# Row numbers of a sorted block of edges: turned increments on TensorE in place of three sums on VectorE

## The chip, the core and the metric

The kernel runs on one core of a Trainium2 chip. The metric is the time of one execution on the device in microseconds (us). Five engines work side by side, each with its own instruction queue: TensorE (PE in the rows; PEld is its weight load), VectorE (DVE), ScalarE (ACT), GpSimd (POOL) and SyncE (SP). They wait for one another by semaphores only.

## The reference

A graph layer with four attention heads, over 12,500 nodes of 256 features and 200,000 edges that are given sorted by `dst`, followed by a residual sum and a layer norm. With `row` = `src` and `col` = `dst` of the edges:

```python
def head(w1, bb1, w2, bb2, a1, aab1, a2, aab2):
    feats = jnp.maximum(x @ w1 + bb1, 0.0) @ w2 + bb2
    x_cat = jnp.concatenate([feats[row], feats[col], elem[:, None]], axis=1)
    hid = jnp.maximum(x_cat @ a1 + aab1, 0.0)
    e1 = (hid @ a2 + aab2)[:, 0]
    e1 = jax.nn.leaky_relu(e1, negative_slope=0.2)
    w = jnp.exp(e1 - jnp.max(e1))
    pooled = jax.ops.segment_sum(w[:, None] * feats[col], row, num_segments=n)
    row_sum = jax.ops.segment_sum(w, row, num_segments=n) + 1e-10
    return pooled / row_sum[:, None]
h = jax.vmap(head)(W1, b1, W2, b2, A1, ab1, A2, ab2)
x = _layernorm(x + jnp.transpose(h, (1, 0, 2)).reshape(n, -1), axis=-1)
```

The sums run over the edges of one `row`, and the edges come in the order of `col`. So the kernel first brings them into the order of the windows of 125 nodes that `row` falls in (`W` = 100 windows).

## The kernel before, in words

The program has four stages: a short preparation (to some 165 us) that counts the edges of each window and works out tables; the sort loop (to some 1380 us); the main loop over 1664 tiles of 128 sorted edges (to some 4510 us); and the end with the residual sum and the norm. The change touches the preparation and the sort loop, and one counter at the end.

The sort loop works on 100 blocks (`BLOCKS`) of 2000 edges, four blocks (`PER`) to a round; the feature and attention tables of the nodes (the `hidden`, `feats`, `p_product`, `q_product` products) are made beside it, one group of 500 nodes a round. Each block is cut into four quarters (`j`). The order of the work on each engine is written out by hand, in `group` of each engine, as a software pipeline over the blocks: in the step of block `b`, TensorE counts block `b` (`prefix`, L822), places block `b-2` (`place`, L833) and turns the rows of block `b-3` (`turn_rows`).

A sorted record table in memory, `sorted_rows`, has rows of 16 edges (a chunk). A block's edges fall into at most `KC_MAX` = 320 chunks of its own count, and those of each window lie together. The block adds its chunks to `sorted_rows` by indirect DMA, and needs for each of its chunks the row number there. For chunk `k` of a block that is `k` plus the sum of those increments of the block whose window begins at or before `k`. The table `steps` has, for each of the 100 blocks on one partition, 101 thresholds (the block's chunk at which each window begins) and 101 increments.

The steps of a block's row numbers, as the program has them:

- TensorE, `turn_rows` (L837, second quarter): turns the block's chunks, three products (L843), and spreads the block's 202 numbers of `steps` to all 128 partitions, three products of 202 columns against a one-hot row (L846; `step_p` holds the numbers split into three bf16 parts). It waits for ScalarE's copy of the sums and, by `s_row_f`, for the row sums of the block before.
- ScalarE, `take_rows` (third quarter): copies thresholds, increments and chunks from PSUM to `rows_out` (L1082, L1083).
- VectorE, `row_ids` (L1443, fourth quarter, behind the picks and ahead of the quarter's `chunks`): three sums (L1449), one for each 128 chunks (`k`), that compare the 101 thresholds with the chunk's number on each partition, multiply by the increments and add up; then the sum plus the chunk's number as an integer (L1454).
- GpSimd, `scatter` (L688): three indirect DMAs (L694) that add the block's chunks to `sorted_rows`.

The other work of VectorE in the loop is `pick` (L1403), `split` (L1412 to L1418), `slots` (L1424, L1428), `chunks` (L1438) and `p_sum` (L1461). GpSimd has beside the scatters `split_p`, four steps (L705, L707, L710, L712) for each of the four parts of a round; its order is written out at L714.

Of the kernel before, what the change touches and what calls it, by code (L numbers as in the profile page):

```python
# [22 lines left out]
ALU = mybir.AluOpType  # L23
# [3 lines left out]
BF16 = mybir.dt.bfloat16  # L27
# [3 lines left out]
def gnn_layer(nc, x, src, dst, weight, W1, b1, W2, b2, A1, ab1, A2, ab2, out):  # L31
# [13 lines left out]
    CH = 4  # L45
# [5 lines left out]
    KB = [128, 128, 64]  # L51
    CHUNK_AT = KC_MAX // 2
# [38 lines left out]
    with ctx:  # L91
# [117 lines left out]
        rows_out = carve_z(2 * (2 * (W + 1) + 3 * SF)).rearrange("p (b n) -> p b n", b=2)  # L209
        step_out = carve_z(3 * (W + 1)).rearrange("p (k n) -> p k n", k=3)  # L210
# [3 lines left out]
        iota_k = carve_z(KC_MAX // 2).bitcast(BF16)  # L214
# [17 lines left out]
        step_p = carve_z(3 * (W + 1)).bitcast(BF16).rearrange("p (u n) -> p u n", u=3)  # L232
# [43 lines left out]
        s_turned = sem("s_turned")  # L276
        s_rows = sem("s_rows")
# [16 lines left out]
        s_passed_c = sem("s_passed_c")  # L294
# [323 lines left out]
        def _(pool):  # L618
# [9 lines left out]
            pool.iota(iota_k, [[1, KC_MAX]], base=-(KC_MAX // 2), channel_multiplier=0, allow_small_or_imprecise_dtypes=True).then_inc(s_const, 1)  # L628
# [59 lines left out]
            def scatter(g, b):  # L688
                h = g * PER + (b - 3)
                pool.wait_ge(s_row_i, h + 1)  # L690
                since(pool, s_scat, h * 48)
                pool.sem_inc(s_passed, 1)
                for k in range(3):
                    pool.indirect_dma_start(  # L694
                        out=sorted_rows, out_offset=bass.IndirectOffsetOnAxis(ap=row_i[0:KB[k], (b - 3) % 2, k:k + 1], axis=0),
                        in_=rows_out[0:KB[k], (b - 3) % 2, 2 * (W + 1) + k * SF:2 * (W + 1) + (k + 1) * SF], in_offset=None, compute_op=ALU.add).then_inc(s_scat, 16)
# [88 lines left out]
        def _(pe):  # L785
# [24 lines left out]
            pe.matmul(psum[:, 1, 0:W], ones_f[0:BLOCKS, :], count_c[0:BLOCKS, (CB - 1) * P:(CB - 1) * P + W], start=True, stop=True).then_inc(s_fold_mm, 1)  # L810
            pe.wait_ge(s_tables, 1)
# [25 lines left out]
            def turn_rows(g, b):  # L837

                h = g * PER + (b - 3)
                pe.wait_ge(s_sum_ev, h + 1)  # L840
                since(pe, s_row_f, h)
                for k in range(3):
                    pe.matmul(psum[0:KB[k], 4, 2 * (W + 1) + k * SF:2 * (W + 1) + (k + 1) * SF], chunk_t[0:SF, k * P:k * P + KB[k]], ident_b[0:SF, 0:SF], start=True, stop=True)  # L843
                own = ident_b[0:BLOCKS, bass.ds(h, 1)].to_broadcast([BLOCKS, P])
                for u in range(3):
                    mm = pe.matmul(psum[:, 4, 0:2 * (W + 1)], own, step_p[0:BLOCKS, u, :], start=(u == 0), stop=(u == 2))  # L846
                mm.then_inc(s_turned, 1)
# [185 lines left out]
        def _(act):  # L1033
# [42 lines left out]
            def take_rows(g, b):  # L1076

                h, r = g * PER + (b - 3), (b - 3) % 2
                act.wait_ge(s_turned, h + 1)
                since(act, s_scat, h * 48 - 48)  # L1080
                full = 2 * (W + 1) + 2 * SF
                act.activation(rows_out[:, r, 0:full], psum[:, 4, 0:full], ACT.Copy)  # L1082
                act.activation(rows_out[0:KB[2], r, full:], psum[0:KB[2], 4, full:full + SF], ACT.Copy).then_inc(s_rows, 1)  # L1083
# [169 lines left out]
        def _(dve):  # L1253
# [120 lines left out]
            dve.tensor_copy(step_p[B, 0, :], steps[B, :]).then_inc(s_base, 1)  # L1374
            dve.wait_ge(s_base, 23)
            dve.tensor_tensor(steps[B, :], steps[B, :], step_p[B, 0, :], ALU.subtract).then_inc(s_base, 1)
            dve.wait_ge(s_base, 24)
            dve.tensor_copy(step_p[B, 1, :], steps[B, :]).then_inc(s_base, 1)
            dve.wait_ge(s_base, 25)
            dve.tensor_tensor(step_p[B, 2, :], steps[B, :], step_p[B, 1, :], ALU.subtract).then_inc(s_base, 1)  # L1380
# [52 lines left out]
            def chunks(g, b, j):  # L1433
# [6 lines left out]
                                  iota_k[0:EP, :].rearrange("p (k u) -> p k u", u=2).unsqueeze(1).to_broadcast([EP, CH, KC_MAX // 2, 2]),  # L1440
                                  ALU.is_equal).then_inc(s_chunks, 1)

            def row_ids(g, b):  # L1443

                h, r = g * PER + (b - 3), (b - 3) % 2
                dve.wait_ge(s_rows, h + 1)
                since(dve, s_row_i, h)
                for k in range(3):
                    op = dve.scalar_tensor_tensor(out=step_out[:, k, :], in0=rows_out[:, r, 0:W + 1], scalar=chunk_id[:, k:k + 1],  # L1449
                                                  in1=rows_out[:, r, W + 1:2 * W + 2], op0=ALU.is_le, op1=ALU.mult,  # L1450
                                                  accum_out=row_f[:, k:k + 1])
                op.then_inc(s_row_f, 1)
                dve.wait_ge(s_row_f, h + 1)
                dve.tensor_tensor(row_i[:, r, 0:3], row_f[:, :], chunk_id[:, :], ALU.add).then_inc(s_row_i, 1)  # L1454
# [12 lines left out]
            def group(g):  # L1467
                for q in range(PER * 4):
# [7 lines left out]
                    if j == 3 and live_b(g, b, -3):  # L1476
                        row_ids(g, b)
                    if live_b(g, b, -1):
                        chunks(g, b, j)
# [205 lines left out]
            def finish(i, k):  # L1685
# [17 lines left out]
                if live_c(i, k, -1):  # L1703
                    b = (k - 1) % CR
                    dve.wait_ge(s_c_stats, g)
                    dve.sem_inc(s_passed_c, 1)
# [33 lines left out]
```

## Time and profile before

| | us |
|---|---|
| three runs, median (lowest to highest) | 4697.35 (4694.32 to 4699.96) |
| the profiled execution | 4701.9 |
| its span, first to last instruction | 4700.1 |
| busy in it: TensorE | 4129.9 (88%) |
| VectorE | 4321.0 (92%) |
| ScalarE | 3820.4 (81%) |
| GpSimd | 2722.4 (58%) |

The shares of busy time are means over stages that have different limits, so a change in one stage is read from that stage. In the rows, times of a start count from the first instruction of the span; "L1449" is a line of the kernel; `z<-z` says which tile is written and which are read (many small tiles are carved out of one, `z`); what stands behind `<-` in brackets is what the engine had waited for. Instructions that begin before the one in front has ended overlap with it by the engine's own pipeline.

### The profile page before, as it was taken

What the parts mean: (1) busy time and instruction counts of PE and PEld (TensorE: products, weight loads), DVE (VectorE), ACT (ScalarE), POOL (GpSimd) and SP (SyncE); (2) the same over time, 40 slices, a digit from 0 to 9 for tenths busy, and PEclk for the clock granted to TensorE, in tenths of its full rate; (3) what the DMA queues carried; (4) which work ended last, traced back from release to release, by engine and by line L of the source; (5) the groups of instructions that cost most, each with busy time, mean ns of one, the idle gap of its engine ahead of it and who ended that gap; (6) DMA issues with size and microseconds to landing.
All of it is one profiled execution on the core that took longest, in us unless ns stands there. A gap on an engine that the chain in (4) does not pass through costs nothing.

```text
span 4700.1 us, 133571 instructions
## 1 busy us (share of the span) xinstructions
PE 4129.9 (88%) x24914; PEld 2923.9 (62%) x24915; DVE 4321.0 (92%) x24178; ACT 3820.4 (81%) x12983; POOL 2722.4 (58%) x2884
## 2 busy tenths in 40 slices
PE   1589898989868999999999999999999999999990
PEld 1255454555446777777777777777777777777760
DVE  8799999999968999999999999999999999999988
ACT  1588888888847888888888888888888888888874
POOL 5477777777755555555555555555555555555535
PEclk9799999999989999999999999999999999999995
DMA  2134444444447777777777777777777777777757
GB/s 88 44 85 92 86 90 88 87 90 86 89 112 231 226 223 222 226 225 226 225 224 225 224 220 228 224 225 225 227 222 222 225 225 226 224 225 224 220 158 218
DMA packets 266917, 851.82 MB, mean 181 GB/s; under 512 B 107916, under 2 KB 109584, under 8 KB 266861
## 3 DMA queue, kind: packets, MB, share of 16 engines
q0 software_dynamic: 169920, 673.54, 51.6%
q1 hardware_dynamic: 63543, 160.18, 11.3%
q10 hardware_dynamic: 33398, 17.49, 1.4%
q8 instruction: 19, 0.31, 0.0%
q14 instruction: 37, 0.30, 0.0%
HBM read 739.10 MB, written 111.90 MB: 181 GB/s over the span
## 4 chain that ended last, share of the span: by engine, by line
PE 37%; ACT 27%; issue 3%; DVE 2%; DMA 1%; ACTq 0%; POOL 0%; SPq 0%; DVEq 0%; POOLq 0%
ACT z L1169 18%; PE psum L975 15%; PE psum L979 9%; PE psum L962 8%; ACT onehot L1198 3%; ACT onehot_t L1187 3%; PE psum L988 3%; ACT onehot L1202 2%; DMA p_win<-p_table 1%; PE psum L943 1%; DVE z L1697 1%; DVE z L1690 1%; PE psum L999 0%; ACT onehot L1200 0%; DVE z L1713 0%
## 5 line engine op out<-in xcount | busy, mean ns | idle before, releaser
L753 POOL DMA_INDIRECT z<-qf_table,rec x1664 | 1595.3, 959 | 1471.4 <-PE psum L962 1016.3
L1169 ACT ACTIVATE z<-z 128x64 f32<-128x64 f32 x6656 | 1651.2, 335 | 0.0
L975 PE MATMUL psum<-p_win,onehot_t 128*128 x9984 | 1407.5, 274 | 91.0 <-ACT onehot_t L1187 66.2
L975 PEld LDWEIGHTS psum<-p_win,onehot_t 128*128 128x128 bf16 x9984 | 967.0, 97 | 539.1 <-issue 213.7
L962 PE MATMUL psum<-z,onehot 128*128 128x260 f32 x3328 | 1032.2, 392 | 3.7 <-DVE acc L1625 2.8
L979 PE MATMUL psum<-z,ident 128*128 128x258 f32 x3328 | 1003.1, 383 | 0.0
L1576 DVE SCALAR_TENSOR_TENSOR z<-z,a_b 128x129 f32<-128x129 f32 x3328 | 881.0, 289 | 5.2 <-issue 4.4
L1576 DVE SCALAR_TENSOR_TENSOR z<-psum,a_b 128x129 f32<-128x129 f32 x3328 | 826.4, 285 | 0.0
L1566 DVE TENSOR_TENSOR z<-z,psum 128x258 f32<-128x258 f32 x1664 | 697.9, 419 | 104.3 <-PE psum L979 103.5
L1625 DVE TENSOR_TENSOR acc<-acc,psum 125x260 f32 x1664 | 700.5, 421 | 26.3 <-PE psum L962 4.4
L962 PEld LDWEIGHTS psum<-z,onehot 128*128 128x128 f32 x3328 | 577.2, 190 | 92.9 <-DVE acc L1625 18.9
L694 POOL DMA_INDIRECT sorted_rows<-z x300 | 481.5, 1605 | 259.8 <-DVE z L1454 159.5
L1187 ACT ACTIVATE onehot_t<-psum 128x512 bf16<-128x512 f32 x416 | 243.4, 585 | 446.3 <-PE psum L988 446.3
L1198 ACT ACTIVATE onehot<-iota_row,rec 128x125 f32<-128x125 f32 x1664 | 525.6, 389 | 20.1 <-PE psum L962 12.0
L979 PEld LDWEIGHTS psum<-z,ident 128*128 128x128 f32 x3328 | 502.4, 190 | 20.5
L1055 ACT ACTIVATE z<-iota_win,z 125x100 bf16<-125x100 bf16 x1600 | 469.4, 368 | 56.3 <-DMA base_rows<-z 56.3
L856 PE MATMUL psum<-acc 128*128 128x500 f32 x800 | 404.3, 629 | 5.6 <-ACT acc L1089 5.6
L1438 DVE TENSOR_TENSOR acc<-z 125x1280 bf16<-125x1280 bf16 x400 | 374.6, 937 | 0.8 <-issue 0.8
L1403 DVE SCALAR_TENSOR_TENSOR z<-psum,z 125x100 f32<-125x100 f32 x1600 | 320.2, 255 | 36.7 <-PE psum L822 34.6
L988 PE MATMUL psum<-ident,onehot 128*128 128x128 f32 x1664 | 261.7, 280 | 56.1 <-ACT onehot L1202 55.9
L1202 ACT ACTIVATE onehot<-onehot,ones_f 128x500 f32<-128x500 f32 x416 | 298.2, 717 | 0.0
L988 PEld LDWEIGHTS psum<-ident,onehot 128*128 128x128 f32 x1664 | 191.6, 141 | 160.9 <-ACT onehot L1202 139.3
(217 smaller groups left out, 5291.6 us busy)
## 6 DMA issues: line engine op xcount, KB each, us to landing
p_table<-acc SPq DMA_DIRECT2D x100, 338.6 KB
p_win<-p_table SPq DMA_DIRECT2D x100, 338.6 KB
z<-qf_table,rec POOLq DMA_INDIRECT x1664, 4.6
qf_table<-acc SPq DMA_DIRECT2D x75, 339.5 KB
acc<-in_x_dram SPq DMA_DIRECT2D x25, 448.0 KB
z<-in_x_dram SPq DMA_DIRECT2D x20, 560.0 KB
out_dram<-z ACTq DMA_DIRECT2D x20, 560.0 KB
qf_table<-z SPq DMA_DIRECT2D x25, 339.5 KB
```

Source lines behind the costliest of these rows:

```text
L694: pool.indirect_dma_start(out=sorted_rows, out_offset=bass.IndirectOffsetOnAxis(ap=row_i[0:KB[k], (b - 3) % 2, k:k + 1], axis=0), in_=rows ...
L753: pool.indirect_dma_start(out=z_t[:, o + j, :], out_offset=None, in_=qf_table, in_offset=bass.IndirectOffsetOnAxis(ap=rec[:, o + j, 3:4].b ...
L962: pe.matmul(psum[:, 4 + j % 2, 0:H * HF], onehot[:, slot, :], z_t[:, slot, ZW:QW], start=True, stop=True)\
L975: mm = pe.matmul(to, onehot_t[:, j, :], p_flat[:, bass.ds((w % 2) * (3 * ZW) + (part * ZW + o), n)], start=(part == 0), stop=(part == 2 an ...
L979: mm = pe.matmul(z_two(slot), ident[:, :], z_t[:, slot, NA:ZW], start=False, stop=True, skip_group_check=True)
L988: mm = pe.transpose(psum[:, 6, j * P:(j + 1) * P], onehot[:, ((k + off) * SB + u * HALF_SB + j) % RING, :], ident[:, :])
L1055: op = act.activation(win_oh[0:EP, b % 2, c, :], iota_win[0:EP, 0, :], ACT.Abs, scale=-1.0, bias=edge_win[0:EP, bass.ds((g * PER + b) * CB ...
L1169: op = act.activation(z_t[:, slot, o:o + DO], z_t[:, slot, o:o + DO], ACT.Copy, scale=z_t[:, slot, o + DO:o + HF])
L1198: op = act.activation(onehot[:, oo + j, 0:WN], iota_row[:, :], ACT.Abs, scale=-1.0, bias=rec[:, oo + j, 0:1])
L1566: dve.tensor_tensor(own, own, z_one(slot), ALU.add).then_inc(s_z_added, 1)
L1576: return dve.scalar_tensor_tensor(out=own, in0=of, scalar=0.0, in1=a2_b[:, h * AT:(h + 1) * AT], op0=ALU.max, op1=ALU.mult, accum_out=e_ra ...
L1625: dve.tensor_tensor(a, a, psum[0:WN, 4 + j % 2, 0:H * HF], ALU.add).then_inc(s_acc, 1)
```

## The change

VectorE no longer sums for each partition. It compares, with a window's threshold on each of 101 partitions, the numbers of 384 chunks along the free axis: one comparison a block gives a table `passed` of ones and zeros (`pass_rows`, in the fourth quarter of the step of block `b`, for block `b-2`). TensorE multiplies each 128 columns of that table with the block's column of increments, in two bf16 parts (the coarse part and the rest), so that for each chunk two sums arrive on the chunk's partition. ScalarE copies them together with the chunks (6 columns in place of 202). `row_ids` is then two additions of 128x3: the coarse sum plus the chunk's number, and that plus the rest, as an integer.

For this the thresholds and increments are turned once in the preparation, by two products on TensorE, so that windows lie on partitions and blocks along the free axis; VectorE takes them out of PSUM into `thr_t` and `inc_t`. TensorE waits in `turn_rows` for ScalarE's copy of the block before (`s_rows`) and for the block's comparison (`s_passed_rows`) and no longer for `s_row_f`.

```diff
@@ setup @@
+    KC3 = 3 * 128
+    ROW_AT = 6
...
-        rows_out = carve_z(2 * (2 * (W + 1) + 3 * SF)).rearrange("p (b n) -> p b n", b=2)
-        step_out = carve_z(3 * (W + 1)).rearrange("p (k n) -> p k n", k=3)
+        rows_out = carve_z(2 * (ROW_AT + 3 * SF)).rearrange("p (b n) -> p b n", b=2)
+        thr_t = carve_z(BLOCKS)
+        inc_t = carve_z(BLOCKS).bitcast(BF16).rearrange("p (n u) -> p n u", u=2)
+        inc_rest = carve_z(BLOCKS)
+        passed = carve_z(KC3).bitcast(BF16).rearrange("p (b n) -> p b n", b=2)
...
-        iota_k = carve_z(KC_MAX // 2).bitcast(BF16)
+        iota_k = carve_z(KC3 // 2).bitcast(BF16)
...
-        step_p = carve_z(3 * (W + 1)).bitcast(BF16).rearrange("p (u n) -> p u n", u=3)
@@ TensorE, preparation @@
+            pe.wait_ge(s_base, 21)
+            pe.transpose(psum[0:W + 1, 6, 0:BLOCKS], steps[0:BLOCKS, 0:W + 1], ident[0:BLOCKS, 0:BLOCKS])
+            pe.transpose(psum[0:W + 1, 7, 0:BLOCKS], steps[0:BLOCKS, W + 1:2 * W + 2], ident[0:BLOCKS, 0:BLOCKS]).then_inc(s_fold_mm, 1)
@@ TensorE, turn_rows @@
-                since(pe, s_row_f, h)
+                since(pe, s_rows, h)
+                pe.wait_ge(s_passed_rows, h + 1)
...
-                own = ident_b[0:BLOCKS, bass.ds(h, 1)].to_broadcast([BLOCKS, P])
-                for u in range(3):
-                    mm = pe.matmul(psum[:, 4, 0:2 * (W + 1)], own, step_p[0:BLOCKS, u, :], start=(u == 0), stop=(u == 2))
+                own = inc_t[0:W + 1, group_at(h), :].rearrange("p a u -> p (a u)")
+                for k in range(3):
+                    mm = pe.matmul(psum[:, 4, 2 * k:2 * k + 2], passed[0:W + 1, (b - 3) % 2, k * P:(k + 1) * P], own, start=True, stop=True)
                 mm.then_inc(s_turned, 1)
@@ ScalarE, take_rows @@
-                full = 2 * (W + 1) + 2 * SF
+                full = ROW_AT + 2 * SF
@@ VectorE, preparation @@
-            dve.tensor_copy(step_p[B, 0, :], steps[B, :]).then_inc(s_base, 1)
-            dve.wait_ge(s_base, 23)
-            dve.tensor_tensor(steps[B, :], steps[B, :], step_p[B, 0, :], ALU.subtract).then_inc(s_base, 1)
+            K = slice(0, W + 1)
+            dve.wait_ge(s_fold_mm, 3)
+            dve.tensor_copy(inc_t[K, :, 0], psum[K, 7, 0:BLOCKS]).then_inc(s_base, 1)
+            dve.tensor_scalar(thr_t[K, :], psum[K, 6, 0:BLOCKS], float(-(KC_MAX // 2)), None, ALU.add).then_inc(s_base, 1)
             dve.wait_ge(s_base, 24)
-            dve.tensor_copy(step_p[B, 1, :], steps[B, :]).then_inc(s_base, 1)
+            dve.tensor_tensor(inc_rest[K, :], psum[K, 7, 0:BLOCKS], inc_t[K, :, 0], ALU.subtract).then_inc(s_base, 1)
             dve.wait_ge(s_base, 25)
-            dve.tensor_tensor(step_p[B, 2, :], steps[B, :], step_p[B, 1, :], ALU.subtract).then_inc(s_base, 1)
+            dve.tensor_copy(inc_t[K, :, 1], inc_rest[K, :]).then_inc(s_base, 1)
@@ VectorE, sort loop @@
-                for k in range(3):
-                    op = dve.scalar_tensor_tensor(out=step_out[:, k, :], in0=rows_out[:, r, 0:W + 1], scalar=chunk_id[:, k:k + 1],
-                                                  in1=rows_out[:, r, W + 1:2 * W + 2], op0=ALU.is_le, op1=ALU.mult,
-                                                  accum_out=row_f[:, k:k + 1])
-                op.then_inc(s_row_f, 1)
+                parts = rows_out[:, r, 0:6].rearrange("p (k u) -> p k u", u=2)
+                dve.tensor_tensor(row_f[:, :], parts[:, :, 0], chunk_id[:, :], ALU.add).then_inc(s_row_f, 1)
                 dve.wait_ge(s_row_f, h + 1)
-                dve.tensor_tensor(row_i[:, r, 0:3], row_f[:, :], chunk_id[:, :], ALU.add).then_inc(s_row_i, 1)
+                dve.tensor_tensor(row_i[:, r, 0:3], row_f[:, :], parts[:, :, 1], ALU.add).then_inc(s_row_i, 1)
+
+            def pass_rows(g, b):
+
+                h, r = g * PER + (b - 2), (b - 2) % 2
+                since(dve, s_turned, h - 1)
+                dve.tensor_scalar(passed[0:W + 1, r, :], iota_k[0:W + 1, :], thr_t[0:W + 1, group_at(h)], None, ALU.is_ge).then_inc(s_passed_rows, 1)
...
                     if j == 3 and live_b(g, b, -3):
                         row_ids(g, b)
+                    if j == 3 and live_b(g, b, -2):
+                        pass_rows(g, b)
```

Left out of the diff are the places where the wider `iota_k` and the shorter `rows_out` are named, the new semaphore, and the counter `s_passed_c`, whose one increment in the last stage now goes to `s_passed`.

## Rows read from the trace of the kernel before

**Rows 1.** Busy us (instructions) of each engine, TensorE's granted clock, DMA: 260 to 1280 us.

```profile
260.00:1280.00 1020.00, 913.85 (x4869) 512.80 (x4868) 973.25 (x4451) 888.98 (x2438) 762.87 (x609) 0.95 0.41 88
```

**Rows 2.** Who waited for whom, 260 to 1280 us: total us, times, longest us.

```profile
PE psum L843 <- DVE z L1449: 36.0, 21, 2.4
...
DVE z L1428 <- DVE z L1424: 21.0, 86, 0.3
...
PE psum L822 <- DVE z L1403: 14.5, 27, 1.3
PE psum L879 <- DVE acc L1461: 12.6, 20, 2.3
```

**Rows 3.** VectorE by line, 260 to 1280 us: count | busy us, mean ns | idle before.

```profile
L1449 DVE SCALAR_TENSOR_TENSOR z<-z 128x101 f32<-128x101 f32 x261 | 141.3, 590 | 1.7 <-ACT z L1083 1.7
...
L1454 DVE TENSOR_TENSOR z<-z 128x3 int32<-128x3 f32 x88 | 19.6, 223 | 3.0
```

**Rows 4.** VectorE in order of time, first block of a round: start us, duration us.

```profile
564.19 0.32 DVE L1449 SCALAR_TENSOR_TENSOR z<-z 128x101 f32<-128x101 f32 x1
...
565.04 0.16 DVE L1454 TENSOR_TENSOR z<-z 128x3 int32<-128x3 f32 x1
565.12 0.83 DVE L1438 TENSOR_TENSOR acc<-z 125x1280 bf16<-125x1280 bf16 x1
565.86 0.17 DVE L1412 CAST z<-z 125x16 int32<-125x16 f32 x1
566.06 0.20 DVE L1414 TENSOR_SCALAR z<-z 125x16 int32<-125x16 int32 x1
```

**Rows 5.** VectorE in order of time, the round's other blocks and the next round's first.

```profile
573.25 0.32 DVE L1449 SCALAR_TENSOR_TENSOR z<-z 128x101 f32<-128x101 f32 x1
...
584.72 0.43 DVE L1449 SCALAR_TENSOR_TENSOR z<-z 128x101 f32<-128x101 f32 x1
...
585.08 0.66 DVE L1449 SCALAR_TENSOR_TENSOR z<-z 128x101 f32<-128x101 f32 x1
...
585.67 1.25 DVE L1449 SCALAR_TENSOR_TENSOR z<-z 128x101 f32<-128x101 f32 x1
...
587.04 1.24 DVE L1438 TENSOR_TENSOR acc<-z 125x1280 bf16<-125x1280 bf16 x1
...
597.76 1.12 DVE L1449 SCALAR_TENSOR_TENSOR z<-z 128x101 f32<-128x101 f32 x1
...
610.23 0.32 DVE L1449 SCALAR_TENSOR_TENSOR z<-z 128x101 f32<-128x101 f32 x1
```

**Rows 6.** GpSimd in order of time, beside the block at 584.72 us.

```profile
584.98 0.65 POOL L705 CAST acc<-acc 125x516 bf16<-125x516 f32 x1
585.71 1.09 POOL L707 TENSOR_TENSOR acc<-acc 125x516 f32<-125x516 f32 x1
586.97 0.64 POOL L710 CAST acc<-acc 125x516 bf16<-125x516 f32 x1 [0.17 <-POOL acc L707]
```

**Rows 7.** Three VectorE lines of other stages: duration ns min/median/max, starts, shape.

```profile
L1378 DVE CAST z<-z x1: 267/267/267, 150.2 to 150.2; 100x202 bf16<-100x202 f32 x1
...
L1383 DVE TENSOR_TENSOR z<-z x1: 1715/1715/1715, 150.9 to 150.9; 100x1500 f32<-100x1500 f32 x1
...
L1501 DVE TENSOR_SCALAR acc<-acc,z x1: 1086/1086/1086, 1371.4 to 1371.4; 100x1664 bf16<-100x1664 f32 x1
```

**Rows 8.** TensorE and ScalarE by line, 260 to 1280 us.

```profile
L846 PE MATMUL psum<-z 100*128 100x202 bf16 x261 | 38.4, 256 | 0.0
...
L1082 ACT ACTIVATE z<-psum 128x394 f32<-128x394 f32 x87 | 41.7, 479 | 0.0
```

**Rows 9.** VectorE in order of time, in the preparation, around four products on TensorE.

```profile
142.77 0.26 DVE L1330 TENSOR_TENSOR z<-z 100x100 f32<-100x100 f32 x1
...
144.37 0.26 DVE L1336 COPY z<-psum 128x100 f32<-128x100 f32 x1 [1.34 <-PE psum L810]
```

More of the change, by code:

```diff
@@ L276, in gnn_layer @@
         s_turned = sem("s_turned")
+        s_passed_rows = sem("s_passed_rows")
         s_rows = sem("s_rows")
@@ L293, in gnn_layer @@
         s_passed = sem("s_passed")
-        s_passed_c = sem("s_passed_c")
         s_x = sem("s_x")
@@ L627, in _ @@
             pool.iota(iota_win[:, :, :], [[0, CH], [1, W]], base=0, channel_multiplier=0, allow_small_or_imprecise_dtypes=True).then_inc(s_const, 1)
-            pool.iota(iota_k, [[1, KC_MAX]], base=-(KC_MAX // 2), channel_multiplier=0, allow_small_or_imprecise_dtypes=True).then_inc(s_const, 1)
+            pool.iota(iota_k, [[1, KC3]], base=-(KC_MAX // 2), channel_multiplier=0, allow_small_or_imprecise_dtypes=True).then_inc(s_const, 1)
             pool.iota(iota_s, [[1, S], [0, 2]], base=0, channel_multiplier=0, allow_small_or_imprecise_dtypes=True).then_inc(s_const, 1)
@@ L695, in scatter @@
                         out=sorted_rows, out_offset=bass.IndirectOffsetOnAxis(ap=row_i[0:KB[k], (b - 3) % 2, k:k + 1], axis=0),
-                        in_=rows_out[0:KB[k], (b - 3) % 2, 2 * (W + 1) + k * SF:2 * (W + 1) + (k + 1) * SF], in_offset=None, compute_op=ALU.add).then_inc(s_scat, 16)
+                        in_=rows_out[0:KB[k], (b - 3) % 2, ROW_AT + k * SF:ROW_AT + (k + 1) * SF], in_offset=None, compute_op=ALU.add).then_inc(s_scat, 16)
             def split_p(g, w):
@@ L840, in turn_rows @@
                 pe.wait_ge(s_sum_ev, h + 1)
-                since(pe, s_row_f, h)
+                since(pe, s_rows, h)
+                pe.wait_ge(s_passed_rows, h + 1)
                 for k in range(3):
-                    pe.matmul(psum[0:KB[k], 4, 2 * (W + 1) + k * SF:2 * (W + 1) + (k + 1) * SF], chunk_t[0:SF, k * P:k * P + KB[k]], ident_b[0:SF, 0:SF], start=True, stop=True)
-                own = ident_b[0:BLOCKS, bass.ds(h, 1)].to_broadcast([BLOCKS, P])
-                for u in range(3):
-                    mm = pe.matmul(psum[:, 4, 0:2 * (W + 1)], own, step_p[0:BLOCKS, u, :], start=(u == 0), stop=(u == 2))
+                    pe.matmul(psum[0:KB[k], 4, ROW_AT + k * SF:ROW_AT + (k + 1) * SF], chunk_t[0:SF, k * P:k * P + KB[k]], ident_b[0:SF, 0:SF], start=True, stop=True)
+                own = inc_t[0:W + 1, group_at(h), :].rearrange("p a u -> p (a u)")
+                for k in range(3):
+                    mm = pe.matmul(psum[:, 4, 2 * k:2 * k + 2], passed[0:W + 1, (b - 3) % 2, k * P:(k + 1) * P], own, start=True, stop=True)
                 mm.then_inc(s_turned, 1)
@@ L1439, in chunks @@
                                   chunk_p[0:EP, j * CH:(j + 1) * CH, :].unsqueeze(2).to_broadcast([EP, CH, KC_MAX // 2, 2]),
-                                  iota_k[0:EP, :].rearrange("p (k u) -> p k u", u=2).unsqueeze(1).to_broadcast([EP, CH, KC_MAX // 2, 2]),
+                                  iota_k[0:EP, 0:KC_MAX].rearrange("p (k u) -> p k u", u=2).unsqueeze(1).to_broadcast([EP, CH, KC_MAX // 2, 2]),
                                   ALU.is_equal).then_inc(s_chunks, 1)
@@ L1705, in finish @@
                     dve.wait_ge(s_c_stats, g)
-                    dve.sem_inc(s_passed_c, 1)
+                    dve.sem_inc(s_passed, 1)
                     for v in range(CG):
```

## Prediction

> **What bounds the kernel now.** The change lies in the sort loop, the stretch that places the 100 blocks of edges, and in a few instructions ahead of it; so the stretch is read alone, not the page. The first view is the busy time by stretch [rows 1]: in 1020 us in the middle of the sort loop VectorE is busy for 973.25, TensorE for 913.85, ScalarE for 888.98, GpSimd for 762.87. VectorE is idle for 46.75 us. All four are well loaded, so the second view is who waits for whom there [rows 2]. Of VectorE's idle time 21.0 us is the step from one of its own instructions to the next that needs its result (L1424 to L1428, 86 times, 0.24 us each), while TensorE stood for VectorE for 36.0 + 14.5 + 12.6 = 63.1 us. VectorE sets the pace here, and the others follow it.
>
> The third view is the instructions that the change removes, grouped by line [rows 3]: the three sums of a block (L1449) are busy for 141.3 us in 87 blocks, 1.62 us a block. The fourth, VectorE in order of time, says why that is much. In a block like that at 564 us [rows 4] the stretch from the first sum to the next VectorE work (L1438) goes from 564.19 to 565.12, 0.93 us. Two blocks later [rows 5] the same stretch goes from 584.72 to 587.04, 2.32 us, though the instructions are the same. GpSimd in order of time gives the reason [rows 6]: at 584.98, 585.71 and 586.97 it begins the steps of splitting a P tile, and the second and third sum end just behind such a step: the second at 585.74 (585.08 and 0.66), L705 at 585.63; the third at 586.92, L707 at 586.80. Sum and split step take turns; neither runs beside the other. Four blocks make a round, 564.19 to 610.23 [rows 4, 5], 46 us, of which two meet splits (584.72 and 597.76, whose first sum takes 1.12) and two don't (564.19, 573.25). Of the mean of 1.62 us a free block holds 0.93 less the 0.12 around L1454, 0.81. The excess of 0.81, with 0.06 that L1454 takes over its free 0.16 (19.6 us in 88) [rows 3], falls on two blocks of four: some 1.74 us each. So the stretch is 0.93 us in 50 blocks and about 2.67 us in 50.
>
> **The change, part by part.** *VectorE, free block.* Out go three sums with their accumulator reads. L1454 stays, another addition of its size (128x3) comes in front of it, and one comparison (101x384, bf16 in and out) behind. The second addition needs the first: such a pair stands 0.20 us apart where small (565.86 to 566.06) [rows 4], and at most the first's 0.16 and the 0.24 of L1424 to L1428 [rows 2], 0.40. I take 0.20, the row of small tiles. The step behind an addition with no need of it is 0.08 (565.04 to 565.12) [rows 4]; the comparison takes its thresholds by the block's number, an address to be worked out, and so I take 0.12, an estimate, up to 0.20. The comparison isn't in the trace. A cast of 202 elements in SBUF takes 267 ns, and L1501, the same kind of comparison with a column of thresholds from f32, takes 1086 ns for 1664 [rows 7]: 0.56 ns an element and 154 ns beside it. That is 369 ns for 384, of which the next instruction begins 80 ns earlier, as behind L1454: 0.29 us. Lower end: nothing per element, 0.08. Upper end: the addition of 1500 f32 elements in 1715 ns [rows 7], 1.04 ns an element over the same 154: 554 ns, so 0.47. I take 0.29, from the row of the same operation. New stretch: 0.20 + 0.12 + 0.29 = 0.61, a gain of 0.32; ends 0.36 (0.57 gained) and 1.07 (0.14 lost).
>
> The Trainium skill, "VectorE: DVE Perf Modes", section on the perf-mode tier table, puts an operation with one bf16 source in SBUF at four elements a cycle of 0.96 GHz; L1501 shows about two, with an f32 source, and no row here shows four. By it the comparison would be an estimated 0.10 us + 0.15 us, the step 0.17 instead of 0.29, and the sum below 12 us lower.
>
> *VectorE, block that meets splits.* Four instructions that take turns with GpSimd (three sums, L1454) become three. The split work that must fit in is the same, VectorE's own part is shorter by the same 0.32. The gain could be nothing, if each of the three still waits out a split step, or reach the stall itself. I take 0.32, since over a round VectorE's and GpSimd's turns add up and only VectorE's part has changed.
>
> *TensorE.* Three products of 202 columns (L846, 38.4 us for 261 [rows 8]) become three of 2 columns, with as many weight loads. The gain is below 38.4 us in this stretch and taken as nothing, since TensorE waits for VectorE (63.1 us [rows 2]); that cover ends when VectorE has gained as much. The products now wait for the comparison of their block instead of for the sums of the block before. Both stand at the same place of VectorE's order, in the fourth quarter of the block before; the old wait ends with the third sum, the new one with the comparison, 0.69 against some 0.8 us from the start of the stretch. Behind it queue the four placing products of the quarter, a hidden product and the next prefix; ScalarE's copy and VectorE's picks wait for them. It is the 36.0 us of [rows 2] and I leave it so. VectorE's new wait, for the products of two blocks before, is over long before: those rows have been copied out when the additions begin.
>
> *ScalarE.* Its copy (L1082, 479 ns for 394 columns [rows 8]) shrinks to 198 columns. ScalarE isn't last; between nothing and 0.479 us a block, taken as nothing.
>
> *Ahead of the loop.* VectorE now waits for TensorE to turn two tables of 100 rows. The same detour, four small products, costs it from 143.03 (the end of the addition that began at 142.77) to 144.37, 1.34 us [rows 9]. Four steps of 202 elements give way to four of 100 beside it. I take 0.9 us lost, between 0 and 2. The wider index row on GpSimd, the freed buffers and the shared counter at the end are on no path: nothing.
>
> Sum: 100 x 0.32 = 32.0 gained, 0.9 lost: 31.1 us. The profiled execution took 4701.9 us (span 4700.1 and 1.8 around it), which would become 4670.8. The median of the runs is 4.55 below the profiled one: 4666 us. What is under 0.2%, 9.4 us, can't be told from no change.
>
> **The rivals.** *More than that.* With fewer turns in the long stretch, split steps run beside work that doesn't stop them, the picks. If half of the 1.74 us goes: 50 x 0.87 = 43.5 more, 4623 us. For it: the stall is larger than the work. Against it: the number of turns falls only from four to three, and at 63 us TensorE begins to be last.
>
> *Hardly anything.* The comparison costs its upper 0.47, so a free block gains 0.93 - 0.79 = 0.14, and in the others each of the three still waits out one split step and gains nothing: 50 x 0.14 - 0.9 = 6.1 us, 4691. For it: in [rows 5, 6] the second and third sum are held by a step each, and an addition of three elements can be held just as long. This is also the case in which the change does what it says and the time is not VectorE's.
>
> *Slower.* All three new instructions wait out a long run of split steps: 1.09, 0.64 and 1.09 (L707, L710 and again one like L707 [rows 6]) and their own 0.61, 3.43 us against 2.67: 50 x 0.76 = 38 lost, 16 gained in the free blocks, 0.9 lost, 4720 us. It decides once the long stretch passes 2.97 us. Against it: the sums meet the same steps today and needed three turns too. The Trainium skill, "SBUF — State Buffer", section "SBUF: two separate sides", speaks for it: VectorE and GpSimd share one pair of ports as an exclusive lock, which an operation in a two-port mode, such as the new comparison, needs against any GpSimd work, one with two SBUF inputs only against GpSimd work that reads SBUF. The turns of [rows 5, 6] agree with the lock; that the comparison needs it no row shows. By it GpSimd's scatters could hold the comparison too.
>
> **How the numbers follow.** Forecast 0.52, more than that 0.15, hardly anything 0.20, slower 0.13. The forecast's own range is 4645 to 4687 (the ends of the pair, the step and the comparison in the free blocks, nothing to twice 0.32 in the others). The range for 8 in 10 takes in the forecast, all of "hardly anything" and about half of "more than that": 4625 to 4702. Faster than 0.2%: 0.52 + 0.15 = 0.67; within: 0.20; slower: 0.13.
>
> **What the profile after would show.** The stretch from the first addition to the quarter's next `chunks` work is 0.61 us in free blocks; the comparison takes 0.37 us there. The round of four blocks is 44.8 instead of 46 us, VectorE still busiest with its idle time no larger. TensorE's wait for the row step stays near 36 us. The preparation ends some 0.9 us later. The forecast is wrong if the long stretch stays at 2.67 us or grows, if TensorE's or ScalarE's row leads among VectorE's waits, or if GpSimd's splits spread into the blocks that are free now.

## The result, and the profile after

The changed kernel takes 4657.73 us (median of four runs, 4653.74 to 4659.34) against 4698.08 for the kernel before on the same chip (4694.32 to 4699.96): ratio 0.9914, 95% interval 0.9897 to 0.9931, 40 us less. The forecast was 4666, 31 us less, within 4625 to 4702. The profiled execution took 4653.74 us, its span is 4652.0.

Busy time by stretch, the middle of the sort loop in the kernel after (columns as in [rows 1]):

```profile
260.00:1280.00 1020.00, 927.56 (x5040) 511.42 (x5038) 962.45 (x4256) 905.50 (x2524) 810.66 (x634) 0.95 0.42 91
```

VectorE is still the busiest by this view, and busy time alone would say that nothing has changed but a few per cent. What has changed is who is late. First the kernel before: GpSimd's waits in that stretch (engine, line, what it waited for, total us, times, longest).

```profile
POOL sorted_rows L694 <- DVE z L1454: 142.6, 40, 5.1
...
POOL sorted_rows L694 <- DMA sorted_rows<-z: 10.3, 4, 3.4
```

And the kernel after, with the rows that answer to [rows 2]:

```profile
POOL sorted_rows L698 <- DMA sorted_rows<-z: 101.4, 44, 3.3
POOL sorted_rows L698 <- issue: 77.4, 227, 4.4
...
PE psum L851 <- DVE z L1466: 19.2, 19, 1.5
...
POOL acc L714 <- POOL acc L711: 15.1, 90, 0.2
...
DVE acc L1473 <- POOL acc L716: 9.5, 4, 3.7
PE psum L829 <- DVE z L1412: 8.8, 18, 0.8
PE psum L887 <- DVE acc L1473: 8.4, 4, 3.0
...
DVE z L1412 <- PE psum L829: 3.1, 5, 1.4
```

GpSimd had waited 142.6 us for VectorE's row numbers; that row is gone. In its place it waits 101.4 us (10.3 before) for the landing of its own scatter of the block before, which is the moment when that scatter's data has been written. Busy 810.66, landings 101.4, the steps between its scatters 77.4 and the pauses inside the splits 15.1 make 1004.6 of 1020 us: GpSimd's queue is full, and of its waits only 0.6 us are for another engine's work. TensorE's waits for VectorE fell from 63.1 us [rows 2] to 19.2 + 8.8 + 8.4 = 36.4.

VectorE by line, the lines that are new or changed most (count | busy us, mean ns):

```profile
L1447 DVE TENSOR_TENSOR acc<-z 125x1280 bf16<-125x1280 bf16 x363 | 317.3, 874 | 0.0
...
L1437 DVE TENSOR_TENSOR z<-z 125x1536 bf16<-125x1536 bf16 x91 | 99.8, 1097 | 22.1 <-DVE z L1433 22.0
...
L1458 DVE TENSOR_TENSOR z<-z 128x3 f32<-128x3 f32 x90 | 42.9, 477 | 0.0
L1426 DVE TENSOR_SCALAR z<-z 125x32 bf16<-125x32 int32 x90 | 42.4, 471 | 3.1
L1466 DVE TENSOR_SCALAR z<-z 101x384 bf16<-101x384 bf16 x90 | 38.9, 432 | 0.0
...
L1460 DVE TENSOR_TENSOR z<-z 128x3 int32<-128x3 f32 x90 | 22.3, 248 | 3.1
```

The same lines of the kernel before (L1417, L1428 and L1438 there):

```profile
L1438 DVE TENSOR_TENSOR acc<-z 125x1280 bf16<-125x1280 bf16 x349 | 328.1, 940 | 0.0
...
L1428 DVE TENSOR_TENSOR z<-z 125x1536 bf16<-125x1536 bf16 x87 | 84.9, 976 | 21.2 <-DVE z L1424 21.0 <-PE psum L833 0.2
...
L1417 DVE TENSOR_SCALAR z<-z 125x32 bf16<-125x32 int32 x88 | 16.5, 188 | 3.0
```

In 1020 us the loop now does 90 blocks instead of 87 (the counts of L1458, and of L1449 over three in [rows 3]): some 11.3 us a block instead of 11.7, which over 100 blocks is about the 40 us. From the start of the first scatter to that of the last it is 1162 us before (214.2 to 1376.1) and 1118 after (214.6 to 1332.5), 44 less in the two profiled executions: the gain lies in the sort loop. The row step itself got shorter by more than that: the three sums and L1454 were busy for 1.62 + 0.22 = 1.85 us a block [rows 3]; the two additions and the comparison are busy for (42.9 + 22.3 + 38.9) / 90 = 1.16. That is 0.69 less, of which some has come back elsewhere: L1426, an instruction of 32 elements that the change doesn't touch, went from 188 to 471 ns, L1437 from 976 to 1097, 0.40 us a block in all. These are turns behind GpSimd's split steps: in 44 of the 90 blocks L1426 takes over 0.25 us, and in each of them it ends 0.03 to 0.04 us behind the end of L711 or L714, two of the split steps. The sums met such steps before. The four `chunks` of a block (L1447) got shorter by 4 x 0.066 us.

### The profile page after: what moved, and what is told of

Read it like the earlier page. It is cut to its first block, busy times and chain, and to the rows that moved or that the text cites. A ratio compares the mean times of both kernels' runs of the same rounds, so it can differ in the third digit from the quotient of the medians.

```text
span 4652.0 us, 133286 instructions
## 1 busy us (share of the span) xinstructions
PE 4100.6 (88%) x24916; PEld 2898.6 (62%) x24917; DVE 4264.7 (92%) x23778; ACT 3803.5 (82%) x12983; POOL 2739.3 (59%) x2884
## 3 DMA queue, kind: packets, MB, share of 16 engines
q1 hardware_dynamic: 63543, 160.18, 11.7%
## 4 chain that ended last, share of the span: by engine, by line
PE 37%; ACT 28%; issue 3%; DVE 2%; DMA 1%; ACTq 0%; POOL 0%; DVEq 0%; SPq 0%; POOLq 0%
ACT z L1177 19%; PE psum L983 15%; PE psum L987 9%; PE psum L970 8%; ACT onehot L1206 3%; ACT onehot_t L1195 3%; PE psum L996 3%; ACT onehot L1210 2%; PE psum L951 1%; DVE z L1711 1%; DVE z L1704 1%; PE psum L1007 0%; DMA p_win<-p_table 0%; DVE z L1727 0%; ACT onehot L1208 0%
## 5 line engine op out<-in xcount | busy, mean ns | idle before, releaser
L970 PEld LDWEIGHTS psum<-z,onehot 128*128 128x128 f32 x3328 | 576.0, 190 | 93.4 <-DVE acc L1639 19.2
L1447 DVE TENSOR_TENSOR acc<-z 125x1280 bf16<-125x1280 bf16 x400 | 349.2, 873 | 0.0
L1412 DVE SCALAR_TENSOR_TENSOR z<-psum,z 125x100 f32<-125x100 f32 x1600 | 319.1, 253 | 25.7 <-PE psum L829 25.4
```

The costliest lines, as they stand in the source:

```text
L970: pe.matmul(psum[:, 4 + j % 2, 0:H * HF], onehot[:, slot, :], z_t[:, slot, ZW:QW], start=True, stop=True)\
```

## The experiments

Each is the changed or the earlier kernel with one thing altered; ratios are to the kernel before on the same chip in the same group. The diffs show the lines that count; the tiles that they write to, the tables that they read and the shifted columns of a buffer are left out. "Over the changed kernel" is the range against its two medians, 4657.73 and 4660.43 us, which were taken in other groups.

**The changed kernel once more.** 

> The changed kernel itself, beside the others of this group for comparison on one chip: 4658 us, ratio 0.991.

Measured: 4660.43 us, ratio 0.9913 (0.9900 to 0.9927). The effect holds in a second group.

**More VectorE work that shares SBUF with GpSimd**

```diff
                 dve.tensor_scalar(passed[0:W + 1, r, :], iota_k[0:W + 1, :], thr_t[0:W + 1, group_at(h)], None, ALU.is_ge).then_inc(s_passed_rows, 1)
+                dve.tensor_tensor(junk[0:EP, 0:280], weight_f[0:EP, 0:280], weight_f[0:EP, 280:560], ALU.add)
```

> The changed kernel (4658 us) with one more VectorE instruction in each block, an addition of 280 f32 numbers from two SBUF inputs behind the comparison: some 0.36 us of VectorE's own, of the kind that takes turns with GpSimd's split steps. Theory (VectorE paces the loop, its own work and its turns with GpSimd add up): 100 x 0.36 = 36 us more, 4694, close to the kernel before. Rival 'turns' (the gain came from shorter turns in the blocks that meet splits): one more turn in 50 blocks gives more than 36, up to 50 x 1.09 + 18 = 72 more, 4730. Rival 'TensorE and ScalarE' (the gain came from their smaller products and copy, and VectorE has slack now): under 10 more, below 4668.

Measured: 4683.28 us, ratio 0.9969 (0.9957 to 0.9981), 23 to 26 us over the changed kernel: less than the 36 us of work and more than 10, so none of the three cases.

**More VectorE work that reads PSUM**

```diff
+                for u in range(2 if j == 3 else 0):
+                    dve.scalar_tensor_tensor(out=junk[0:EP, u * P:u * P + W], in0=psum[0:EP, j % 2, u * W:(u + 1) * W], scalar=1.0,
+                                             in1=win_oh[0:EP, b % 2, j * CH + u, :], op0=ALU.mult, op1=ALU.mult,
+                                             accum_out=junk_s[0:EP, u:u + 1])
```

> The changed kernel with two of the pick sums of the fourth quarter done twice: 2 x 0.18 = 0.36 us more VectorE work a block, of a kind that reads PSUM and runs beside GpSimd's split steps. Theory: 36 us more in free blocks and part of it hidden behind split steps in the others: 18 to 36 more, 4676 to 4694, and less than the SBUF addition costs. Rival 'turns': only turns count, so under 10 more, below 4668. Rival 'TensorE and ScalarE': under 10 more, below 4668.

Measured: 4664.13 us, ratio 0.9930 (0.9917 to 0.9944), 4 to 6 us over the changed kernel, and the intervals overlap. The theory that VectorE's own work sets the pace fails here: some 30 of 36 us of its work vanished. Two rivals had that, 'turns' and 'TensorE and ScalarE'; against the second stand the 23 to 26 us of the SBUF addition above and the run below that puts TensorE's and ScalarE's work back. Where the work went, VectorE in the middle of the loop shows. Of some 32 us in 90 blocks 13 went into its idle time (busy 962.45 us without them, 975.35 with them), 7 came off `chunks` (317.3 to 310.2) and 7 off the first addition (42.9 to 35.6).

```profile
L1453 DVE TENSOR_TENSOR acc<-z 125x1280 bf16<-125x1280 bf16 x361 | 310.2, 859 | 0.0
...
L1414 DVE SCALAR_TENSOR_TENSOR z<-psum,z 125x100 f32<-125x100 f32 x180 | 38.9, 251 | 0.0
```

The doubled picks (L1414) take 251 ns each, as long as the others; so it seems that in blocks with splits they run beside a split step that `chunks` and the additions would otherwise have stood for.

**A tiny addition instead of the long one**

```diff
+                dve.tensor_tensor(junk[0:EP, 0:3], weight_f[0:EP, 0:3], weight_f[0:EP, 280:283], ALU.add)
```

> The changed kernel with one more addition of 125x3 from two SBUF inputs in each block behind the comparison: 0.08 us of VectorE's own, but one more turn with GpSimd's split steps. The addition of 280 elements at the same place cost 23 to 25 us. If the number of turns sets the price, this one costs 15 to 25 as well: 4675 to 4685. If the time sets it in which VectorE holds the shared side, it costs 5 to 8 at most: 4660 to 4668.

Measured: 4675.99 us, ratio 0.9953 (0.9940 to 0.9967), 15 to 18 us over the changed kernel, for 3 elements; the 280 elements cost 23 to 26. So the larger part of the price is the turn, not the length, as the first case had it. VectorE pays some of it: the tiny addition, 0.15 us when free, takes up to 1.05. More is paid on GpSimd: the addition of 280 elements is never held (0.43 to 0.45 us in all 100 blocks), so there it is GpSimd that waits. GpSimd by line, scatters and split steps, the changed kernel first and then this one:

```profile
L698 POOL DMA_INDIRECT sorted_rows<-z x273 | 441.8, 1618 | 179.4 <-DMA sorted_rows<-z 101.4 <-issue 77.4 <-DVE acc L1473 0.6
L716 POOL TENSOR_TENSOR acc<-acc 125x516 bf16<-125x516 f32 x91 | 124.2, 1364 | 7.3
L711 POOL TENSOR_TENSOR acc<-acc 125x516 f32<-125x516 f32 x90 | 118.1, 1312 | 7.5
L709 POOL CAST acc<-acc 125x516 bf16<-125x516 f32 x90 | 94.0, 1045 | 0.0
L714 POOL CAST acc<-acc 125x516 bf16<-125x516 f32 x90 | 58.3, 648 | 15.1 <-POOL acc L711 15.1
```

```profile
L699 POOL DMA_INDIRECT sorted_rows<-z x267 | 452.3, 1694 | 172.9 <-DMA sorted_rows<-z 91.4 <-issue 72.3 <-DVE z L1461 7.6
L717 POOL TENSOR_TENSOR acc<-acc 125x516 bf16<-125x516 f32 x91 | 126.5, 1390 | 7.3
L712 POOL TENSOR_TENSOR acc<-acc 125x516 f32<-125x516 f32 x90 | 105.5, 1172 | 7.5
L710 POOL CAST acc<-acc 125x516 bf16<-125x516 f32 x90 | 94.0, 1045 | 0.0
L715 POOL CAST acc<-acc 125x516 bf16<-125x516 f32 x90 | 65.8, 731 | 15.1 <-POOL acc L712 15.1
```

Three scatters and four steps a block: 3 x 1.618 + 1.364 + 1.312 + 1.045 + 0.648 = 9.22 us in the changed kernel, 3 x 1.694 + 1.390 + 1.172 + 1.045 + 0.731 = 9.42 in this one. 0.20 us a block, 20 us in 100 blocks, is about the loss. The sum is steady, 9.22 in the second measurement of the changed kernel too, but it doesn't tell the two additions apart: with 280 elements it is 9.4 as well.

**What TensorE and ScalarE were spared, put back**

```diff
+                for u in range(3):
+                    pe.matmul(psum[:, 4, ROW_AT + 2 * SF:ROW_AT + 2 * SF + 196], iota_k[0:BLOCKS, 0:P], iota_k[0:BLOCKS, 0:196], start=(u == 0), stop=(u == 2))
...
-                full = ROW_AT + 2 * SF
+                full = ROW_AT + 2 * SF + 196
```

> The changed kernel with TensorE's three products of some 200 columns and ScalarE's copy of 394 + 96 columns put back in the row step (their numbers are not used): what the change took from those two engines is undone, VectorE's part is kept. Theory: no more than 5 us, 4658 to 4663. Rival 'TensorE and ScalarE': most of the 40 us come back, 4680 to 4698. Rival 'turns': 4658.

Measured: 4665.23 us, ratio 0.9930 (0.9917 to 0.9944), 5 to 8 us over the changed kernel, with overlapping intervals. That is at or a little over the theory's 5 and far from the rival's 22 to 40: the smaller products and the smaller copy are at most a fifth of the gain.

**A comparison of f32 numbers**

```diff
-                dve.tensor_scalar(passed[0:W + 1, r, :], iota_k[0:W + 1, :], thr_t[0:W + 1, group_at(h)], None, ALU.is_ge).then_inc(s_passed_rows, 1)
+                dve.tensor_scalar(passed[0:W + 1, r, :], iota_kf[0:W + 1, :], thr_t[0:W + 1, group_at(h)], None, ALU.is_ge).then_inc(s_passed_rows, 1)
```

> The changed kernel with the comparison reading its chunk numbers as f32 instead of bf16 (output still bf16). By the row of the comparison of the last stage (1664 f32 elements in 1086 ns) it should take 0.37 us against the 0.31 us of the bf16 one in free blocks. Theory: 100 x 0.06 to 0.10 = 6 to 10 us more, 4664 to 4668. Rivals: no change, 4658.

Measured: 4663.47 us, ratio 0.9928 (0.9914 to 0.9941), 3 to 6 us more, again within overlapping intervals: in total time undecided. The comparison itself is plain, by its line (duration ns min/median/max), bf16 and f32:

```profile
L1466 DVE TENSOR_SCALAR z<-z x100: 305/321/1162, 199.0 to 1306.8; 101x384 bf16<-101x384 bf16 x100
```

```profile
L1468 DVE TENSOR_SCALAR z<-z x100: 405/421/1265, 199.9 to 1313.6; 101x384 bf16<-101x384 f32 x100
```

100 ns for 384 elements.

**Both kernels without the split steps**

```diff
+            pool.memset(p_out, 0.0)
...
-                pool.tensor_copy(p_out[0:WN, b, 0:ZW], pf).then_inc(s_p_hi, 1)
...
-                pool.tensor_tensor(p_out[0:WN, b, 2 * ZW:3 * ZW], pf, p_out[0:WN, b, ZW:2 * ZW], ALU.subtract).then_inc(s_p_lo, 1)
+                pool.sem_inc(s_p_lo, 1)
```

> The kernel before with GpSimd's four split steps left out (the P table stays zero, so the output is another): nobody takes turns with VectorE any more. Every block should then have the free stretch of 0.93 us. The stalls that VectorE has beyond its free work are some 1.85 us a block (11.68 us a block against 9.06 and 0.6 for p_sum, with 0.17 of waits); if VectorE still paced the loop the time would fall by up to 170 us, to 4530, but TensorE waits for VectorE only some 63 us in 1020, so TensorE or ScalarE should stop it earlier: 4600 to 4640.

> The changed kernel with the same four steps left out, to be set against the kernel before without them. Theory 'own work' (0.36 us a block whatever GpSimd does): 36 us below that one. Theory 'lock' (what counts is the time in which VectorE and GpSimd exclude each other, and beyond it TensorE and ScalarE pace the loop): without splits VectorE is no longer last and the change is worth under 15 us there.

Measured: 4631.52 us without splits before (ratio 0.9849, 0.9834 to 0.9864), 4629.16 after (0.9850, 0.9835 to 0.9865). Without splits the change is worth nothing that can be measured, as theory 'lock' had it. VectorE's waits for TensorE's prefix say why, first before, then after (L816 and L823 are the prefix):

```profile
DVE z L1397 <- PE psum L816: 100.0, 87, 2.6
```

```profile
DVE z L1406 <- PE psum L823: 113.7, 113, 2.3
```

VectorE waits 100 us and more for it, against 3.1 in the changed kernel with splits. So TensorE and ScalarE allow about 4630. What both kernels take beyond it hangs on GpSimd's splits, by their own time or by what they hold up: 69 us before (4700.55 in this group) and 31 after (4660.43).

**The comparison two quarters earlier**

```diff
-                    if j == 3 and live_b(g, b, -2):
+                    if j == 1 and live_b(g, b, -2):
                         pass_rows(g, b)
```

> The changed kernel with the comparison two quarters earlier in VectorE's order (second instead of fourth quarter), apart from the two additions: the same work, but the three instructions no longer stand in a row, so that a split step can run beside the picks between them. If the turns in a row are what costs, 5 to 15 us less: 4643 to 4653. If only the sum of the work counts, 4658 to 4661 as now. TensorE's products wait for the comparison no longer in either case.

Measured: 4694.31 us, ratio 0.9990 (0.9981 to 0.9999). Neither case: with the same work in another place nearly all of the gain is gone. VectorE's largest wait there is for GpSimd's splits:

```profile
DVE acc L1473 <- POOL acc L716: 50.6, 18, 5.3
```

`p_sum` (L1473) needs the buffer of a split two parts back, and that split stands in GpSimd's queue behind scatters. GpSimd's block is longer: its steps add up to 9.45 us by the sum above (9.22 in the changed kernel), and it waits 113.4 us for landings (101.4).

**The additions moved to TensorE and ScalarE**

```diff
+                act.activation(row_i[:, r, 0:3], psum[:, 4, 0:3], ACT.Copy)
...
-                    if j == 3 and live_b(g, b, -3):
-                        row_ids(g, b)
```

with a row of chunk numbers in the comparison's table and six products of one column.

> The changed kernel without the two additions on VectorE: TensorE adds the chunk's number (a 102nd row of the comparison's table holds it) and the two parts in PSUM by six products of one column, and ScalarE copies the row numbers out as integers. VectorE loses 0.33 us a block and two turns with GpSimd; ScalarE gains one small copy of some 0.2 us, TensorE three small products. Without any split steps both kernels ran at about 4630, which is what TensorE and ScalarE allow, so at most 30 us are to be had. Theory 'VectorE and GpSimd exclude each other': 10 to 25 of them, 4635 to 4650. Rival 'TensorE and ScalarE are last now': no gain or a loss of up to 20, 4658 to 4680.

Measured: 4679.70 us, ratio 0.9959 (0.9946 to 0.9973), 19 to 22 us slower than the changed kernel. The number lies in the range of the rival 'TensorE and ScalarE'. The waits show two things: TensorE waits 28.2 us for ScalarE's copy of the chunks (L1083), and VectorE waits again for a split.

```profile
DVE acc L1470 <- POOL acc L715: 38.0, 13, 5.3
...
PE psum L850 <- ACT z L1083: 28.2, 22, 1.4
```

In the changed kernel VectorE's wait for a split was 9.5 us, and TensorE's for this copy 2.7. GpSimd's queue has a part in it: it waits 102.3 us for landings and hardly for rows, and its steps add up to 9.37 us a block, 0.14 more than in the changed kernel. How much of the loss is ScalarE's extra copy isn't told apart, so a number in the rival's range doesn't show the rival's cause.

**Another order on GpSimd**

```diff
-            order = [(split_p, -1, 3), (scatter, 0, 0), (scatter, 0, 1), (scatter, 0, 2), (split_p, 0, 0), (split_p, 0, 1),
-                     (scatter, 0, 3), (split_p, 0, 2)]
+            order = [(scatter, 0, 0), (split_p, -1, 2), (scatter, 0, 1), (split_p, -1, 3), (scatter, 0, 2), (split_p, 0, 0),
+                     (split_p, 0, 1), (scatter, 0, 3)]
```

> The changed kernel with another order on GpSimd alone: two of a round's four splits move in between the three scatters that today wait for one another's landing, so that a split runs while a scatter lands. Same work everywhere. Theory 'GpSimd's queue is last now' (in the changed kernel it is busy for 811 us of 1020, waits 101 for landings, 77 between its scatters and 15 inside the splits, and no longer for VectorE's rows): the landings, some 4.5 us a round, are covered and the time falls by 10 to 30 us, to 4630 to 4650, near the 4630 that both kernels reach without splits. Rival 'VectorE's turns still pace the loop': no change, 4655 to 4665. Third case: splits now meet blocks that were free, and the time grows to 4670 or more.

> The kernel before with the same new order on GpSimd. There GpSimd waits 143 us of 1020 for VectorE's rows and 10 for landings: it has slack. Theory: covering landings gains nothing, 4690 to 4700; it may lose up to 20 where splits now meet the sums of blocks that were free. If it falls by 20 or more as well, the order of the splits against VectorE's work is what counts, and not GpSimd's own queue.

Measured: on the changed kernel 4647.36 us, ratio 0.9887 (0.9872 to 0.9901), the fastest with all of its work and within the theory's 4630 to 4650; on the kernel before 4712.57 us, ratio 1.0027 (1.0017 to 1.0037), slower, a loss of the size that the theory allowed. GpSimd's waits in the changed kernel with the new order, with VectorE's largest:

```profile
POOL sorted_rows L698 <- DVE z L1460: 80.9, 46, 5.2
...
DVE z L1412 <- PE psum L829: 62.6, 69, 2.3
POOL sorted_rows L698 <- DMA sorted_rows<-z: 43.9, 19, 2.4
```

and in the kernel before with it:

```profile
POOL sorted_rows L694 <- DVE z L1454: 186.4, 64, 5.0
```

The landings went from 101.4 to 43.9 us, GpSimd has slack again and VectorE begins to wait for TensorE. In the kernel before, the same order only made GpSimd wait longer for VectorE. The new order also changes which of VectorE's instructions meet a split: VectorE's busy time fell from 962.45 to 913.67 us after the change, and from 973.25 to 936.68 before it, where the time rose. So the runs show that this order on GpSimd pays after the change and not before it; that the landings alone are worth the gain is not shown. The 10 to 13 us between the changed kernel with its own order and with this one come from different groups: the interval overlaps a little with those of the changed kernel (0.9901 against 0.9897 and 0.9900), while all four runs (4644.46 to 4648.51) lie below all nine of the changed kernel (4653.74 to 4662.53).

## Why the prediction was right, and where its reasons were not

**The pace before.** That VectorE was late in the kernel before holds: GpSimd waited 142.6 us for its rows, TensorE 63.1 us, and the new order on GpSimd gained nothing there.

**The sum.** The forecast was 8 us above the measured 4657.73, and the time lies well inside its range. That it came so near is in part luck: the term of the free blocks was right, that of the blocks with splits was not, and much of what it missed came back at other instructions. The forecast's own range of 4645 to 4687 doesn't follow from the ends that it names; added up (50 x 0.57 + 50 x 0.64 - 0.9 gained, 50 x 0.14 + 0.9 lost) they give 4638 to 4705.

**The free block.** VectorE in order of time, a block that meets no split, answers to [rows 4]:

```profile
593.21 0.15 DVE L1458 TENSOR_TENSOR z<-z 128x3 f32<-128x3 f32 x1
593.40 0.16 DVE L1460 TENSOR_TENSOR z<-z 128x3 int32<-128x3 f32 x1
593.53 0.36 DVE L1466 TENSOR_SCALAR z<-z 101x384 bf16<-101x384 bf16 x1
593.81 0.81 DVE L1447 TENSOR_TENSOR acc<-z 125x1280 bf16<-125x1280 bf16 x1
```

The pair 0.19 us (0.20 forecast), the step behind 0.13 (0.12), the comparison's step 0.28 (0.29), the stretch 0.60 (0.61). In the middle of the loop 45 of 90 blocks have such a short stretch, 0.50 to 0.63 us, 0.58 in the mean; before, 44 of 87 had 0.92 to 0.94. This term held.

The comparison's step came out right by two errors that met. The prediction took 0.56 ns an element and 154 ns beside it from a cast and a comparison. The f32 comparison above and L1501 [rows 7], two comparisons, give (1086 - 405) / (1664 - 384) = 0.53 ns an element and 201 ns beside it; with the same 201 ns the bf16 one is left with (305 - 201) / 384 = 0.27 ns an element. The Trainium skill's rule for bf16 ("VectorE: DVE Perf Modes", the perf-mode tier table: four elements a cycle, two from f32) is borne out as a difference: 384 elements cost 100 ns more from f32, which is what a quarter cycle of 0.96 GHz more for each would give.

**The blocks that meet splits.** Here the term was mis-sized. Forecast: 0.32 us less, 2.35. A block that answers to [rows 5], VectorE and then GpSimd:

```profile
580.45 0.25 DVE L1412 SCALAR_TENSOR_TENSOR z<-psum,z 125x100 f32<-125x100 f32 x1
...
580.63 1.00 DVE L1458 TENSOR_TENSOR z<-z 128x3 f32<-128x3 f32 x1
581.67 0.16 DVE L1460 TENSOR_TENSOR z<-z 128x3 int32<-128x3 f32 x1
581.79 0.71 DVE L1466 TENSOR_SCALAR z<-z 101x384 bf16<-101x384 bf16 x1
582.43 0.81 DVE L1447 TENSOR_TENSOR acc<-z 125x1280 bf16<-125x1280 bf16 x1
```

```profile
580.52 1.09 POOL L711 TENSOR_TENSOR acc<-acc 125x516 f32<-125x516 f32 x1
581.78 0.61 POOL L714 CAST acc<-acc 125x516 bf16<-125x516 f32 x1 [0.17 <-POOL acc L711]
```

The stretch is 1.80 us, not 2.35: the first addition waits out L711, the second fits into the pause of 0.17 us that GpSimd has inside a split, and the comparison waits out L714. The other blocks bear it out: in the 45 with a long stretch it is 1.56 us in the mean (1.70 in the second measurement, in 44), against 2.70 in 43 before, and in all 24 blocks whose first addition ends behind L711 the second isn't held (in the 19 whose first ends behind L716 it is, by L709). The gain there is 1.0 to 1.14 us and not 0.32, even more than the 0.87 of the rival "more than that". But turns that no longer happen there happen later, at L1426 and L1437, so that a block in the mean is 0.4 us shorter and not 0.7. The forecast's rule, that the turns add up and the gain is VectorE's own 0.32 in every block, gave nearly the right sum. As a rule it fell: 0.36 us of pick work a block cost 0.04 to 0.06, and an addition of three elements cost 0.15 to 0.18. What counts is how VectorE's instructions and GpSimd's exclude each other.

That exclusion is the rule of the Trainium skill, "SBUF — State Buffer", section "SBUF: two separate sides", which the prediction weighed in "slower". The rows of after agree: the comparison takes 0.71 us instead of 0.36 and ends behind L714, as do all 24 of the 90 comparisons that take over 0.45 us. That scatters are held as well agrees with their mean of 1.618 us going to 1.694 with the tiny addition. The loss that "slower" drew from it, though, didn't come: the three instructions met fewer steps than the sums had (88 of 270 took clearly longer than free, in 90 blocks, against 123 of 261 sums in 87). These turns pass without a semaphore in the kernel, so the opening sentence, by which the engines wait for one another by semaphores only, leaves them out.

**What is late next.** The prediction said TensorE, at 63 us. It was GpSimd, together with the turns that lengthen its steps: with rows arriving earlier, its scatters wait for the landing of the one before, 101.4 us, and the splits behind them in its queue hold VectorE's `p_sum`. This step was missing, and the profile of before had what it needed: 142.6 us of slack in GpSimd, and 10.3 us of landings that would grow as soon as rows came sooner. The new order on GpSimd agrees: it gains 10 to 13 us after the change and loses 14 before it.

**TensorE and ScalarE.** Taken as nothing; at most 5 to 8 us, not told apart from nothing.

TensorE's wait at the row step fell to 19.2 us where I left it at 36.0, and VectorE's idle time in the stretch grew from 46.75 to 57.55 us where I had it no larger.

**The preparation.** Forecast 0.9 us lost; from the last step of the tables to the next one that both kernels share it is 151.17 - 149.38 = 1.79 us after, against 150.78 - 149.13 = 1.65 before: 0.14 lost. The two transposes cost VectorE 0.45 us of idle time and not 1.34. VectorE in order of time, before and after:

```profile
149.13 0.14 DVE L1371 TENSOR_SCALAR z<-z 100x1 f32<-100x1 f32 x1
...
150.78 0.20 DVE L1382 COPY z<-z 100x100 f32<-100x100 f32 x1
```

```profile
149.38 0.15 DVE L1379 TENSOR_SCALAR z<-z 100x1 f32<-100x1 f32 x1
...
150.28 0.27 DVE L1384 CAST z<-psum 101x100 bf16<-101x100 f32 x1 [0.45 <-PE psum L817]
...
151.17 0.20 DVE L1391 COPY z<-z 100x100 f32<-100x100 f32 x1
```

**What stays open.** Why the comparison two quarters earlier costs 35 us is shown only as far as VectorE waits 50.6 us for splits and a block takes longer on GpSimd (9.45 us of steps, not 9.22); how the phases of the two engines lock there isn't settled. Of the 31 us that the changed kernel has above the one without splits, another order on GpSimd takes off 10 to 13; the rest wasn't traced further. Why the kernel before got 14 us slower with that order is shown only as longer waits, GpSimd's for rows (142.6 to 186.4 us) and TensorE's at the row step (36.0 to 49.9).

## What to carry to other kernels

When two engines exclude each other, price an instruction by whether it must take a turn and who waits behind the other one, not by its length alone: three elements in each of 100 blocks cost 15 to 18 us here, and 36 us of work that needs no turn cost 4 to 6. Before promising a gain from a faster engine, read the waits of the engines that wait for it and ask what each will wait for then; a row that is small today (10.3 us of landings) is the next bound. Leaving out the partner's work in both kernels is a cheap way to see whose pace a change can touch at all.

## What the runs showed of the hardware that was not expected

An addition of 3 elements from two SBUF tiles stands as long as a GpSimd step of 125x516 lasts (1.00 us for L1458 beside L711, up to 1.021; 0.15 free), while sums that read PSUM run beside split steps undisturbed (L1412 at 580.45 in 0.25 us; no more than 0.264 in the 1449 of the stretch). A comparison of 384 elements by a column of thresholds takes 305 ns from bf16 and 405 from f32, and a pause of 0.17 us between two dependent GpSimd steps is enough for VectorE to slip an instruction in.
